# Making the four sums of V's quadrants on GpSimd, unscaled, instead of on VectorE

### What is the reference?

```python
prod_s = jnp.einsum('bnt,btm->bnm', lhs_s, rhs_s)
S = jnp.einsum('nm,bmv->bnv', Vs, jax.nn.sigmoid(prod_s + bs))
S = jax.nn.softmax(S, axis=1)
rhs_c = jnp.einsum('kij,bij,bift->kbjft', cheb, S, x_tat)
out = jax.nn.relu(jnp.einsum('kbjft,kfo->bjot', rhs_c, Theta))
```

### Which lines change?

GpSimd makes the four sums from the unscaled quadrants: T1 = B12 - B11, T3 = B22 - B12 and T2 = T3 + B11 into slots of V's split tiles that are still free, and T4 = B21 - T2 in place in the stage. The first three are issued before and between its low halves of tile 0, the fourth behind them. ScalarE makes the high halves from these sums with the scale in the same instruction, and no longer scales quadrants in place. VectorE no longer makes sums; it makes the eight low halves of the sums. The split halves go into the slots in a ring: the split of T2 goes where B12's split was, so it waits for the last product with B12, which is now the fourth and not the fifth; the split of T1 goes where the sum T2 lay, T3's where T1 lay, T4's where T3 lay, so each waits for the low halves before it. The products of tile 1 wait for VectorE's low halves in place of GpSimd's. The order of the other work on VectorE and ScalarE between the tiles of y is changed as well.

```diff
--- before.py
+++ after.py
@@ -110,8 +110,12 @@
 
         VQ_WORDS = 2 * N
         vstage = cut(main_a, 0, 8 * N).rearrange("p (q t n) -> p q t n", q=4, t=QT)
-        junk = vt_a[:, 6 * VQ_WORDS:6 * VQ_WORDS + HN].bitcast(f16)
-        junk_dve = vt_a[:, 6 * VQ_WORDS + HN:6 * VQ_WORDS + 2 * HN].bitcast(f16)
+        junk = vt_a[:, 4 * VQ_WORDS:4 * VQ_WORDS + HN].bitcast(f16)
+        junk_dve = vt_a[:, 4 * VQ_WORDS + HN:4 * VQ_WORDS + 2 * HN].bitcast(f16)
+
+        def v_slot(f):
+
+            return vt_a[:, f * VQ_WORDS:(f + 1) * VQ_WORDS].rearrange("p (t n) -> p t n", t=QT)
         xr = yx_a[0:HC, 0:G * N].rearrange("p (g n) -> p g n", g=G)
         kf = yx_a[0:HC, NT * KC:NT * KC + G * KC].rearrange("p (g c) -> p g c", g=G)
         kx = [v[0:HC].bitcast(f16).rearrange("p (w h c) -> p w h c", w=2, h=2) for v in
@@ -304,7 +308,7 @@
 
 
         names = ("const keep memset am usum sumA tr cp bn mv ut utc uq uas chain iw nmr qt qs dg rg rgs prodE zt tanhE sg tanh0 sig0 el emx eex erc etr erep er "
-                 "xn xth xtl klf klh kll kf kf1 kh klx lr lrh lrl y yh yl vsqa vsqv vsum vsc vh vl vls vs vc bs "
+                 "xn xth xtl klf klh kll kf kf1 kh klx lr lrh lrl y yh yl vsqa vsqv vsum vsc vh vl vc bs "
                  "prod z tanh sig comb hi lo mm t1 u cmax c nmax exp rden osc tr2 pk pkh pkl conv relu x2 chmax chsum chs "
                  "wmax wam wtr wtop wall fc ws wh wl gu gh upl hx0 stat ref sd kmean kshift xk u7 dk s7 sq7 mean mean0 zc0v zc0p zc1 dev var newt rsb zs zh zl_p zl_v gate top dif tix ex2 hw hwtr hwt xb o oev out").split()
         s = {n: sem("s_" + n) for n in names}
@@ -320,11 +324,14 @@
 
         B11, B12, B21, B22 = range(4)
         V_LOAD = (B11, B21, B12, B22)
-        V_B12 = V_T4
-        V_SPLIT = ((V_B11, B11), (V_B21, B21), (V_B12, B12), (V_B22, B22), (V_T3, B22), (V_T1, B12), (V_T2, B11), (V_T4, B21))
+        V_B12 = V_T2
+        T2_AT, T1_AT, T3_AT = V_T1, V_T3, V_T4
+        V_SPLIT = ((V_B11, vstage[:, B11]), (V_B21, vstage[:, B21]), (V_B12, vstage[:, B12]), (V_B22, vstage[:, B22]),
+                   (V_T2, v_slot(T2_AT)), (V_T1, v_slot(T1_AT)), (V_T3, v_slot(T3_AT)), (V_T4, vstage[:, B21]))
         PLAIN = 4
-        FIRST = ((A_11, V_B11, BA, True), (A_12, V_B21, BA, False), (A_11, V_B12, BC, True), (A_12, V_B22, BC, False),
-                 (A_S2, V_B12, BB, True), (A_S1, V_B22, BB, False), (A_S2, V_B11, BA, True), (A_S1, V_B21, BA, False))
+        FIRST = ((A_11, V_B11, BA, True), (A_12, V_B21, BA, False), (A_11, V_B12, BC, True), (A_S2, V_B12, BB, True),
+                 (A_12, V_B22, BC, False), (A_S1, V_B22, BB, False), (A_S2, V_B11, BA, True), (A_S1, V_B21, BA, False))
+        B12_DONE = 4
 
         V_BY_ACT = 6
 
@@ -454,17 +461,11 @@
                 nc.gpsimd.memset(cut(main_a, o_lrr, N), 0.0).then_inc(s["memset"], 1)
 
 
-                pool.wait_ge(s["lrl"], 1)
-                for g in (2, 3):
-                    y_factor(nc.gpsimd, g).then_inc(s["kf1"], 1)
-
-                def v_low_sum(j):
-
-                    f, src = V_SPLIT[j // 2]
-                    h = j % 2
-                    pool.wait_ge(s["vh"], j + 1)
-                    nc.gpsimd.tensor_tensor(vt[:, f, 1, 2 * h:2 * h + 2], vstage[:, src, 2 * h:2 * h + 2], vt[:, f, 0, 2 * h:2 * h + 2],
-                                            ALU.subtract).then_inc(s["vls"], 1)
+                def v_sum(dst, a_, b_, op):
+
+                    for h in range(2):
+                        part = slice(2 * h, 2 * h + 2)
+                        nc.gpsimd.tensor_tensor(dst[:, part], a_[:, part], b_[:, part], op).then_inc(s["vc"], 1)
 
                 def low(q, f, src):
 
@@ -551,12 +552,23 @@
                     low(q, A_S3, z[:, 1, 0])
                     low(q, A_22, z[:, 1, 1])
 
+                for i in (B11, B12):
+                    pool.wait_ge(s_v[i], 16)
+                pool.wait_ge(s["klx"], 2)
+                v_sum(v_slot(T1_AT), vstage[:, B12], vstage[:, B11], ALU.subtract)
+                pool.wait_ge(s_v[B22], 16)
+                v_sum(v_slot(T3_AT), vstage[:, B22], vstage[:, B12], ALU.subtract)
                 low(0, A_11, z[:, 0, 0])
+                pool.wait_ge(s["vc"], 4)
+                v_sum(v_slot(T2_AT), v_slot(T3_AT), vstage[:, B11], ALU.add)
                 low(0, A_12, z[:, 0, 1])
+                for g in (2, 3):
+                    y_factor(nc.gpsimd, g).then_inc(s["kf1"], 1)
                 low(0, A_S2, z[:, 1, 0])
                 low(0, A_S1, z[:, 1, 1])
-                for j in range(2 * PLAIN, 2 * len(V_SPLIT)):
-                    v_low_sum(j)
+                pool.wait_ge(s["vc"], 6)
+                pool.wait_ge(s["vl"], 4)
+                v_sum(vstage[:, B21], vstage[:, B21], v_slot(T2_AT), ALU.subtract)
                 for q in range(NT):
                     def second():
                         if q:
@@ -635,19 +647,11 @@
                     f, src = V_SPLIT[j // 2]
                     h = j % 2
                     dve.wait_ge(s["vh"], j + 1)
-                    nc.vector.scalar_tensor_tensor(vt[:, f, 1, 2 * h:2 * h + 2], vstage[:, src, 2 * h:2 * h + 2], vsc[:, 0:1], vt[:, f, 0, 2 * h:2 * h + 2],
+                    if j // 2 > PLAIN:
+
+                        dve.wait_ge(s["vl"], j - h)
+                    nc.vector.scalar_tensor_tensor(vt[:, f, 1, 2 * h:2 * h + 2], src[:, 2 * h:2 * h + 2], vsc[:, 0:1], vt[:, f, 0, 2 * h:2 * h + 2],
                                                    ALU.mult, ALU.subtract).then_inc(s["vl"], 1)
-
-                def v_combine(i, h, dst, other, op, fresh):
-
-                    wait(dve, s["vc"], 2 * i + h)
-                    dve.wait_ge(s["vs"], (1 + h, 3 + h, 3 + h, 3 + h)[i])
-                    to, by = vstage[:, dst, 2 * h:2 * h + 2], vstage[:, other, 2 * h:2 * h + 2]
-                    if fresh:
-                        done = nc.vector.scalar_tensor_tensor(to, to, vsc[:, 0:1], by, ALU.mult, op)
-                    else:
-                        done = nc.vector.tensor_tensor(to, by if op == ALU.add else to, to if op == ALU.add else by, op)
-                    done.then_inc(s["vc"], 1)
 
                 def moments(b):
 
@@ -937,44 +941,44 @@
 
 
                 y_low(5)
-                v_combine(0, 0, B22, B12, ALU.subtract, True)
+                dve.wait_ge(s["mm"], 2)
+                row_max(0, BA, 0)
                 y_low(6)
-                v_combine(0, 1, B22, B12, ALU.subtract, True)
-                v_combine(1, 0, B12, B11, ALU.subtract, False)
+                ch_max(0, 2)
                 add_bs(1, 0, 0)
                 y_low(7)
-                ch_max(0, 2)
-                v_combine(1, 1, B12, B11, ALU.subtract, False)
                 y_low(8)
-                dve.wait_ge(s["mm"], 2)
-                row_max(0, BA, 0)
-                v_combine(2, 0, B11, B22, ALU.add, False)
+                v_low(8)
                 y_low(9)
+                v_low(9)
                 add_bs(1, 0, 1)
-                v_combine(2, 1, B11, B22, ALU.add, False)
-                dve.wait_ge(s["mm"], 4)
+                y_low(10)
+                v_low(10)
+                dve.wait_ge(s["mm"], 5)
                 row_max(0, BC, 2)
-                y_low(10)
-                v_combine(3, 0, B21, B11, ALU.subtract, True)
                 y_low(11)
-                add_bs(1, 1, 0)
                 nc.vector.tensor_scalar(mx[:, 1:2], mx[:, 0:1], mx[:, 2:3], None, ALU.max).then_inc(s["c"], 1)
                 shift(0, 0)
-                v_combine(3, 1, B21, B11, ALU.subtract, True)
+                v_low(11)
+                add_bs(1, 1, 0)
+                ch_max(0, 0)
                 y_low(12)
-                ch_max(0, 0)
+                v_low(12)
                 add_bs(1, 1, 1)
+                v_low(13)
                 y_low(13)
                 ch_max(0, 1)
                 ch_top(0)
+                v_low(14)
                 y_low(14)
                 y_low(15)
+                v_low(15)
                 dve.wait_ge(s["mm"], 6)
                 row_max(1, BB, 2)
                 nc.vector.tensor_copy(mx[:, 3:4], mx[:, 2:3]).then_inc(s["c"], 1)
                 ch_scale(0)
 
-                dve.wait_ge(s["vls"], 2 * (len(V_SPLIT) - PLAIN))
+                dve.wait_ge(s["vc"], 2 * (len(V_SPLIT) - PLAIN))
                 mask(0, 0)
                 mask(0, 1)
                 low(0, 0)
@@ -1229,20 +1233,16 @@
                     f, src = V_SPLIT[j // 2]
                     h = j % 2
                     act.wait_ge(s["vsc"], 3)
-                    if j // 2 >= PLAIN:
-                        act.wait_ge(s["vc"], j - 2 * PLAIN + 1)
-                    if f == V_T4 and j // 2 > PLAIN:
-
-                        act.wait_ge(s["mm"], 5)
-                    nc.scalar.activation(vt[:, f, 0, 2 * h:2 * h + 2], vstage[:, src, 2 * h:2 * h + 2], ACT.Copy,
-                                         scale=vsc[:, 0:1] if j // 2 < PLAIN else 1.0).then_inc(s["vh"], 1)
-
```

(46 more changed lines are left out.)

### Where does the old version spend its time?

One profiled execution on the slowest core, in us unless ns is written; L12 is line 12 of the kernel. 1 busy time (PEld: TensorE's weight loads), 2 busy tenths in 40 slices (PEclk: granted clock), 3 DMA queues, 4 the chain that ended last, 5 costly groups with the idle time before them and its releaser, 6 DMA issues.

```text
span 393.0 us, 7872 instructions; the slowest of 8 cores (387.3 to 393.0 us)
## 1 busy us (share of the span) xinstructions
PE 371.9 (95%) x3039; PEld 267.5 (68%) x3039; DVE 330.0 (84%) x580; ACT 229.9 (59%) x322; POOL 211.3 (54%) x169
## 2 busy tenths in 40 slices
PE   8988879997999999999999999999999989989896
PEld 6664536563847855874884785587488447979896
DVE  2789698998798989989889898997989987986832
ACT  3698798665536743762853674376185478765500
POOL 3003103999512940880591295089959998798100
PEclk9999669999899999999999999999999999999999
DMA  7960001104041070153116105011330393000112
GB/s 194 322 209 21 28 27 48 59 2 160 3 160 55 3 265 4 56 152 116 55 53 215 53 3 187 13 55 42 120 109 0 108 305 142 3 1 3 42 43 80
DMA packets 11067, 34.55 MB, mean 88 GB/s; under 512 B 1086, under 2 KB 3774, under 8 KB 10518
## 3 DMA queue, kind: packets, MB, share of 16 engines
q1 hardware_dynamic: 11030, 34.05, 26.2%
HBM read 32.28 MB, written 1.57 MB: 86 GB/s over the span
## 4 chain that ended last, share of the span: by engine, by line
PE 52%; DVE 16%; issue 6%; ACT 3%; DMA 2%; POOL 1%; DVEq 0%; SPq 0%; ACTq 0%; POOLq 0%
PE bank L1684 20%; PE bank L1722 20%; PE bank L1898 6%; PE bank L1711 3%; DVE main_arena L821 2%; DVE main_arena L817 2%; DMA main_arena<-in_wt 2%; DVE main_arena L766 1%; DVE ch_max L876 1%; PE bank L1647 1%; DVE yx_arena L756 1%; DVE main_arena L647 1%; POOL main_arena L482 1%; PE bank L1876 1%; ACT main_arena L1309 1%
## 5 line engine op out<-in xcount | busy, mean ns | idle before, releaser
L1684 PE MATMUL bank<-vt_arena,main_arena 128*128 128x512 f16 x588 | 132.3, 379 | 0.9 <-DVE row_arena L835 0.9
L474 POOL TENSOR_TENSOR main_arena<-main_arena 128x512 f16<-128x512 f32 x53 | 67.4, 1294 | 106.0 <-ACT main_arena L1321 95.4
L1722 PE MATMUL bank<-yx_arena,main_arena 128*128 128x192 f16 x1152 | 101.1, 248 | 2.8 <-DVE main_arena L821 2.7
L1722 PEld LDWEIGHTS bank<-yx_arena,main_arena 128*128 128x128 f16 x1152 | 97.0, 99 | 5.6 <-DVE main_arena L821 3.4
L1684 PEld LDWEIGHTS bank<-vt_arena,main_arena 128*128 128x128 f16 x588 | 56.6, 98 | 63.2 <-issue 1.4
L817 DVE SCALAR_TENSOR_TENSOR main_arena<-ch_arena,ch_scale,bank 128x1024 f32<-128x1024 f32 x46 | 57.4, 1277 | 14.8 <-PE bank L1711 13.1
L1358 ACT ACTIVATE main_arena<-main_arena 128x1024 f16<-128x1024 f32 x48 | 50.5, 1053 | 32.7 <-DVE main_arena L817 30.6
L821 DVE TENSOR_TENSOR main_arena<-main_arena 128x1024 f16<-128x1024 f32 x47 | 69.2, 1474 | 0.4 <-ACT main_arena L1358 0.4
L1305 ACT ACTIVATE main_arena<-main_arena 128x1024 f32<-128x1024 f32 x15 | 15.8, 1050 | 41.5 <-DVE main_arena L766 41.5
L1321 ACT ACTIVATE main_arena<-main_arena 128x512 f16<-128x512 f32 x51 | 29.5, 618 | 11.4 <-POOL main_arena L485 11.2
L1898 PE MATMUL bank<-vt_arena 128*128 128x192 f16 x384 | 33.3, 246 | 1.5 <-DVE vt_arena L354 1.3
(11 more groups left out here) (295 smaller groups left out, 547.7 us busy)
## 6 DMA issues: line engine op xcount, KB each, us to landing
ch_arena<-in_cheb SPq DMA_DIRECT2D x23, 512.0 KB, 4.1
main_arena<-in_vst SPq DMA_DIRECT2D x4, 1024.0 KB, 15.5
main_arena<-in_bs SPq DMA_DIRECT2D x8, 512.0 KB, 3.2
ch_arena<-in_wt SPq DMA_DIRECT2D x8, 512.0 KB, 4.1
main_arena<-in_wt SPq DMA_DIRECT2D x4, 1024.0 KB, 9.1
out<-ch_arena SPq DMA_DIRECT2D x8, 192.0 KB, 2.1
x<-in_x SPq DMA_DIRECT2D x2, 384.0 KB, 5.9
x<-in_x SPq DMA_DIRECT2D x1, 768.0 KB, 8.7
```

Of the source, the lines that this page charges most:

```text
L474: nc.gpsimd.tensor_tensor(sig[q % 2][:, SIG_AT[f], 1], src, sig[q % 2][:, SIG_AT[f], 0], ALU.subtract).then_inc(s["lo"], 1)
L1684: last = nc.tensor.matmul(p_l[:, b], sig[q % 2][:, SIG_AT[f], w, t * P:(t + 1) * P], vt[:, v, x, t], start=(start and t == 0 and w == 0 an ...
L1722: last = nc.tensor.matmul(p_d[:, i, 0:C], pkx[:, w, k, t], yx[:, i, t, m, k * C:(k + 1) * C], start=(t == 0 and k == 0 and w == 0 and m == 0),
```

### What were the times without the change?

| what | value |
|---|---|
| time, median of 3 runs | 395.59 us |
| the profiled execution: its time | 394.8 us |
| its span, slowest core | 393.0 us |
| spans of the 8 cores | 387.3 to 393.0 us |
| busy: TensorE matmuls (PE) | 371.9 us, 95% |
| busy: VectorE (DVE) | 330.0 us, 84% |
| busy: ScalarE (ACT) | 229.9 us, 59% |
| busy: GpSimd (POOL) | 211.3 us, 54% |

### What was predicted before the run?

TensorE and VectorE were taken to bound the kernel together from about 61 to 92 us. Terms of 0.5 + 0.5 gave +1 us at most, of which 0.6 was taken: 396.2 us, range 393.9 to 398.6.

### Faster or slower?

New time over old: 1.0166, so slower.

The kernel after the change takes 401.87 us (median of 4 runs, 401.22 to 403.47) against 395.86 us (median of 4 runs, 395.18 to 396.14): 1.0166 of the time before, 95% interval 1.013 to 1.0202, so 6.6 us slower by the ratio. The prediction was 396.2 us with a range of 393.9 to 398.6.

The account below looks back on a forecast made before the run.

Parts of the forecast that it names:

- GpSimd's sums beside the splitting of the quadrants: Ahead of 51 us, GpSimd's work beside VectorE's low half that gates the first product: about 0.5 us more.
- the split of T2 would wait for the fourth product: VectorE's first new low half starts at about 71.6 us, after some 3 us more idle, with all eight behind it.
- 1 us at the first mask: First mask estimated 3 - 2 = 1 us later, of which TensorE, already waiting there, passes on about 0.5 us.
- 2 us less work: VectorE loses eight sums, 12.4 us, and gains eight low halves, about 10.5 us.
- 1.38 us or somewhat less for a low half: Price of each of VectorE's eight new low halves, about 10.5 us for all.
- nothing would be given back behind 105 us: Behind 105 us TensorE is busy all the time, so none of the delay is recovered there.
- The case for the other side: First wait fills with other work, VectorE's 2 us come out in y's last tiles and masks: 394.0 us; faster 0.27.

### Why was the prediction wrong?

The main cause is that the sums of V's quadrants, made by GpSimd in its idle time, hold VectorE. A GpSimd sum of 128 x 1024 float32 takes 2.34 us, and while it runs, a VectorE instruction with two inputs in memory does not start its work; the reverse holds as well. Adding the first six sums alone to the kernel before, with GpSimd's order that goes with them, gave 1.0186 of its time (95% interval 1.0119 to 1.0253), and the whole change gave 1.0166 (1.013 to 1.0202). With the sums replaced by memsets, which read nothing, the changed kernel was at 1.0057 (1.0031 to 1.0083). So about two thirds of the loss go with the sums. The new order on GpSimd costs time by itself too: it moves two instructions that make factors for the y tiles behind GpSimd's low halves, and this alone gave 1.0105 in the kernel before. But there the first product of V was on time, and the 5.0 us lost ahead of it after the change come with the sums.

Point by point:

- The prediction said that GpSimd's sums beside the splitting of the quadrants would cost about 0.5 us, worked out from VectorE's sums, which took 1.22 us alone and 1.8 beside GpSimd. **This is the step that failed.** The first product of V started 5.0 us later in the mean of the eight cores (53.3 us against 48.3). It took a partial overlap for the price of one: in the kernel before, a sum was issued at 69.45 us and GpSimd's instruction ended at 70.14 (core 0), so the 0.6 us was what was left of that instruction. The price of an overlap is up to the whole length of the other's instruction, and more where several follow one another. VectorE's last square went from 1.22 to 3.20 us and its first low half of V from 1.28 to 3.44 us on core 3.
- It counted one held instruction. There were two on the path to the first product, since the square gates the scale of V and the next tiles of y, and the low half gates the product: the square delayed the y tiles by 1.8 us in the mean, and the low half took 1.7 us longer. With only four of the six sums added to the kernel before, the square was held and the low half was not, and the first product started at 51.4 us, between 48.3 and 53.9 with all six.
- It left TensorE's clock out. TensorE stood idle for 3.2 us and not 1.5 before the two tiles of y behind the square. These then took 5.67 us on core 3 at a mean granted clock of 0.53, against 3.10 us at full clock. In the mean of the cores this is 1.3 us, not all of it new: five of the eight cores had run them below full clock in the kernel before too. That the longer idle time is the cause is argued from a comparison: with the square held, in this kernel and in four of the experiments, none of 40 cores ran them at full clock, and with it not held 9 of 40 did.
- It didn't weigh that GpSimd's two factors of y move from 33 us to behind its second low half. Made alone in the kernel before, this move gave 1.0105 (1.007 to 1.014), with the first product on time and the first convolution 3.6 us late. The factors read memory too, and so meet VectorE's later low halves: four of these took 7.58 us on core 2, where 5.1 would do. How much of the loss is this hold, and how much is work that waits for the factors, is not shown.
- It said that the split of T2 would wait for the fourth product and VectorE stand idle for some 3 us before its first new low half. That was right: on core 3 VectorE waited 2.4 us for ScalarE, which waited 2.0 us for TensorE.
- It said that of 1 us at the first mask TensorE would pass on half. The stretch from behind the second product to the first mask grew by 1.3 us in the mean (from 34.7 to 36.0), and from the mask to the first convolution nothing was recovered (4.5 us in both). TensorE's idle time there is a wait for VectorE's mask, so it grows with it and cushions nothing. The 1 us itself was about right: in the changed kernel with memsets and with the factors early, which has almost no holds, the first mask came 1.2 us late (91.2 against 90.0 us in the mean), and the first convolution 1.1.
- It said that VectorE would have 2 us less work, at 1.38 us or somewhat less for a low half. The eight took 1.28 us each in a stretch where GpSimd was idle, 10.2 us in place of 12.4. The 1.38 was itself a mean with a hold in it: on core 0 seven low halves took 1.27 to 1.28 us, and one, issued 0.08 us behind a low half of GpSimd's, took 2.16. It said that nothing would be given back behind 105 us, and nothing was: TensorE was busy for 38.6 us or more of each 40 up to 300 us in both kernels.
- The case for the other side was 394.0 us, from filling the wait with other work. The changed kernel with memsets and with the factors of y early, the nearest to a change without holds, was at 1.0049 (1.0015 to 1.0083), so the change had nothing to win here even then.

What stays open: the share of the ring of slots (each split half written where an earlier one lay) and of the new orders against the late factors of y in the last half per cent (by the traces about 1 and 2 us at the first convolution, but the times can't tell them apart); and the end of the kernel, where the mean span behind the first convolution grew by 2.2 us (295.6 to 297.8). ScalarE's wait there for the last load of `W_base` was 2.3 us in the mean before and 3.4 after, and it varied between cores from 0.8 to 4.2 us before and from 1.9 to 4.3 after. In the profiled executions of the other kernels that last part took 296.3 to 297.5 us, so all of them lie above the kernel before and below the changed one, and no run was made on it.

### What carries over to other kernels?

Idle time of GpSimd is only free for work that reads memory if VectorE runs nothing with two inputs in memory at that time: list VectorE's instructions in the window one by one, and price each overlap at the rest of the GpSimd instruction (here up to 2.3 us on one of 1.3 us), first of all for those that gate TensorE. Don't take the price from a mean over a group that only partly overlapped, and don't expect that moving the work later makes it cheaper: with only the two sums of T2 moved behind VectorE's first two low halves, the loss rose from 1.66% of the time to 4.29%. With all six moved there and the factors of y early it was 3.03%, against 2.49% with the factors early and the sums in their old place, and these two intervals overlap. What was not held here, and can fill such a window, is a GpSimd instruction that only writes, or a VectorE instruction that has one of its two inputs in PSUM.

### What did the runs show of the hardware that I had not expected?

- The hold goes both ways and keeps whole instructions apart. GpSimd's first sum, issued at 32.56 us on core 3, took 4.31 us and ended at 36.87, about 2.3 us behind the end of VectorE's square of 33.44 to 34.65. The sum has the earlier start in the trace and was still the one that waited, so a start in the trace does not tell who holds the other:

```profile
32.56 4.31 POOL L468 TENSOR_TENSOR vt_arena<-main_arena 128x1024 f32<-128x1024 f32 x1 [29.04 <-DVE yx_arena L749]
...
33.44 1.21 DVE L643 CUSTOM_DVE_ANT_0 vt_arena<-main_arena 128x1024 f16<-128x1024 f32 x1
```

- An instruction of VectorE can be held by several of GpSimd's that follow one another: in the changed kernel with GpSimd's factors of y made first, one low half of 1.28 us took 6.58 us, through two sums of 2.35 and 2.33 us and a low half of 1.15 us, on an engine that the profile counts as busy all that time. With only the sums of T2 moved later, one low half issued at 65.32 us on core 3 took 6.76 us: two sums, recorded from 66.37 and 68.66 us on, both went ahead of it.
- GpSimd's memset of 128 x 1024 float32 took 0.95 us and held nothing: the square of VectorE took 1.21 us in the middle of four. The Trainium skill has this rule too ("SBUF — State Buffer", section "Who interferes with whom": a GpSimd instruction that only writes does not contend with VectorE's instructions that have two inputs in memory), and the run agrees.
- Moving two GpSimd instructions (2.07 and 1.16 us, the first of them held) by some 15 us, with nothing added, cost 1.05% of the time.
